# Target attention on eight cores: spreading softmax weights over the partitions from SBUF, one transfer for each user

## The diff under test

Groups 0 to 5 are spread by DMA from the rows in SBUF, one transfer for each user: its source is the one row, read 128 times, and its target that user's columns in `spread` on all partitions. The copy in DRAM and its semaphore are gone; what waited for that copy waits until the transfers of the group before last have landed. Group 5 is spread so too, and TensorE spreads group 6 alone. GpSimd and ScalarE pool pairs 57 to 59 instead of 52 to 55; VectorE pools 48 to 56, nine pairs, between the last steps and group 6's softmax, the first of them a step before its loop ends. Pair 60 alone goes by a late product, where 60 and 61 did. The early part of the output is stored ahead of group 5's transfers, and GpSimd normalises groups 4 and 5.

```diff
--- before.py
+++ after.py
 
 GROUPS = (16, 12, 12, 8, 8, 4, 4)
 
-SPREAD_BY_PE = 2
+LATE_GROUPS = 2
 
 QUADRANT = 32
 QUADRANTS = P // QUADRANT
-LATE_ROWS = 2 * SPREAD_BY_PE
+LATE_ROWS = 2
 FIRST_LATE_ROW = QUADRANT - LATE_ROWS
 
 MASKED_ROWS = 4
...
 TWO_POOLED = (29, 32, 35, 38, 51, 53, 55, 57)
 
 
-POOLED_BY_ACT = 4
-SUMMED_BETWEEN = 3
-BEHIND_LAST_MAXIMUM = 1
+POOLED_BY_ACT = 3
+SUMMED_AHEAD = 4
 
 EARLY_HIDDEN2_BY_DVE = 16
 ALSO_BY_DVE = ()
...
     GROUP_LAST = [GROUP_START[g] + GROUPS[g] - 1 for g in range(N_GROUPS)]
     CHUNK_START = [sum(CHUNKS[:c]) for c in range(len(CHUNKS))]
     GROUP_OF = [g for g in range(N_GROUPS) for _ in range(GROUPS[g])]
-    FIRST_BY_PE = N_GROUPS - SPREAD_BY_PE
-    FIRST_PAIR_BY_PE = GROUP_START[FIRST_BY_PE]
+    FIRST_LATE = N_GROUPS - LATE_GROUPS
+    FIRST_PAIR_BY_PE = GROUP_START[-1]
 
 
 
 
     BY_ACT = range(FIRST_PAIR_BY_PE - POOLED_BY_ACT, FIRST_PAIR_BY_PE)
     USERS_BY_ACT = range(2 * BY_ACT[0], 2 * FIRST_PAIR_BY_PE)
-    PRODUCT_PAIRS = (GROUP_START[-1], GROUP_START[-1] + 1)
+    PRODUCT_PAIRS = (GROUP_START[-1],)
     POOLED_BY_DVE = [p for p in range(N_PAIRS) if p not in BY_ACT and p not in PRODUCT_PAIRS]
 
+    WHOLE = (N_PAIRS - 1,)
     POOL_STEP = {}
     for p in POOLED_BY_DVE:
         g = GROUP_OF[p]
-        if g < FIRST_BY_PE - 1:
+        if g < FIRST_LATE - 1:
             soonest = max([GROUP_LAST[g] + LAG_POOL, *POOL_STEP.values()])
             at_once = 2 if soonest in TWO_POOLED or soonest >= N_PAIRS else 1
             full = sum(step == soonest for step in POOL_STEP.values()) >= at_once
             POOL_STEP[p] = soonest + full
-    LAST_SPREAD = [p for p in POOLED_BY_DVE if GROUP_OF[p] == FIRST_BY_PE - 1]
+    POOL_STEP[GROUP_START[FIRST_LATE - 1]] = WHOLE[0] + LAG_SPLIT1 - 1
+    LAST_SPREAD = [p for p in POOLED_BY_DVE if GROUP_OF[p] == FIRST_LATE - 1 and p not in POOL_STEP]
 
     SCORE_STEP = {g: GROUP_LAST[g] + LAG_SCORE for g in range(N_GROUPS - 1)}
     LATE_SOFTMAX_STEP = N_PAIRS + 1
...
         denominator = sb("denominator", [P, 1])
         spread = sb("spread", [P, SPREAD_BUFS, 2 * max(GROUPS) * ROW])
         pooled = sb("pooled", [P, n_users])
-        kept_dram = nc.dram_tensor("kept_dram", (n_users, ROW), F32, kind="Internal").ap()
 
         layer1_ps = psum("layer1_ps", [P, LAYER1_BUFS, HALVES, 512])
         second_ps = psum("second_ps", [P, LAYER2_BUFS + 1, 512])
...
 
             if g == N_GROUPS - 1:
                 return layer1_ps[:, :, :, LATE_INVERSES].rearrange("p a h r -> p r (a h)")
-            if g == FIRST_BY_PE:
-                rows = layer1_ps[:, :, :, 0:2 * ROW].rearrange("p a h n -> p (a h) n")
-                return rows.rearrange("p q (r n) -> p r q n", r=2)[:, :, :, N_KEYS]
             rows = spread[:, g % SPREAD_BUFS, 0:2 * GROUPS[g] * ROW]
             return rows.rearrange("p (a s n) -> p a s n", s=2, n=ROW)[:, :, :, N_KEYS]
+
+        def users_per_part(g):
+            return 2 * GROUPS[g] // SPREAD_PARTS
+
+        def wait_part(eng, g, part):
+
+            landed = sum(users_per_part(other) for other in range(g % SPREAD_BUFS, g + 1, SPREAD_BUFS))
+            eng.wait_ge(spread_loaded[g % SPREAD_BUFS][part], 16 * landed)
+
+        def wait_kept_free(eng, g):
+
+            if g >= 2:
+                for part in range(SPREAD_PARTS):
+                    wait_part(eng, g - 2, part)
 
         def wait_spread(eng, pair):
 
             g = GROUP_OF[pair]
             part, at = divmod(pair - GROUP_START[g], GROUPS[g] // SPREAD_PARTS)
             if at == 0 or (pair in BY_ACT) != (pair - 1 in BY_ACT):
-                eng.wait_ge(spread_loaded[g % SPREAD_BUFS][part], 16 * (g // SPREAD_BUFS + 1))
+                wait_part(eng, g, part)
 
         def place(user):
 
             row, q = divmod(user, QUADRANTS)
             return q, row
 
+        def to_all_partitions(user):
+
+            q, row = place(user)
+            weights_of_user = kept[QUADRANT * q + row:QUADRANT * q + row + 1, GROUP_OF[user // 2] % 2]
+            (step, n), element = weights_of_user.ap
+            return bass.AP(weights_of_user.tensor, weights_of_user.offset, [[step, n], [0, P], list(element)])
+
         def users_of(g):
 
             return range(2 * GROUP_START[g], 2 * GROUP_LAST[g] + 2)
...
         def late_row(user, n):
 
             row, q = divmod(user - 2 * FIRST_PAIR_BY_PE, QUADRANTS)
-            if row < 2:
-                return layer1_banks[q][:, row * ROW:row * ROW + n]
-            return (second_banks if row == 2 else layer1_banks)[q][:, 0:n]
+            return (second_banks if row == 0 else layer1_banks)[q][:, 0:n]
 
         def by_quadrant(users_of_dram):
 
...
                 s = g % SPREAD_BUFS
 
                 sp.wait_ge(inverse_done, g + 1)
-                first_user, n_rows = 2 * GROUP_START[g], 2 * GROUPS[g] // QUADRANTS
-                rows = by_quadrant(kept_dram[first_user:first_user + 2 * GROUPS[g]])
-                for q in range(QUADRANTS):
-                    at = QUADRANT * q + first_user // QUADRANTS
-                    sp.dma_start(rows[q], kept[at:at + n_rows, g % 2]).then_inc(kept_written, 16)
-
-                sp.wait_ge(kept_written, 16 * QUADRANTS * (g + 1))
-
                 wait(sp, normalised, g - SPREAD_BUFS + 1)
-                n = 2 * GROUPS[g] // SPREAD_PARTS
-                for part in range(SPREAD_PARTS):
-                    part_user = first_user + part * n
-                    row = kept_dram[part_user:part_user + n].rearrange("(o a) n -> o (a n)", o=1)
-                    sp.dma_start(spread[:, s, part * n * ROW:(part + 1) * n * ROW], row.to_broadcast([P, n * ROW])
-                                 ).then_inc(spread_loaded[s][part], 16)
+                for user in users_of(g):
+                    part, at = (user - users_of(g)[0]) // users_per_part(g), (user - users_of(g)[0]) * ROW
+                    sp.dma_start(spread[:, s, at:at + ROW], to_all_partitions(user)).then_inc(spread_loaded[s][part], 16)
+
+            def store_early():
+                sp.wait_ge(normalised, FIRST_LATE - 1)
+                sp.dma_start(out[:, 0:2 * EARLY_PAIRS], pooled[:, 0:2 * EARLY_PAIRS]).then_inc(out_stored, 16)
 
             sp.dma_start(first_sb[:, H1:3 * H1], first[:, H1:3 * H1]).then_inc(key_halves_loaded, 16)
             sp.dma_start(first_sb[:, 3 * H1:], first[:, 3 * H1:]).then_inc(weights1_loaded, 16)
...
             for c in range(FIRST_CHUNKS + 1, CHUNKS_BEFORE_SPREADS):
                 load_keys(c)
             for g in range(N_GROUPS):
-                if g < FIRST_BY_PE:
+                if g == FIRST_LATE:
+                    store_early()
+                if g < N_GROUPS - 1:
                     spread_by_dma(g)
 
                 first_chunk = CHUNKS_BEFORE_SPREADS + g * CHUNKS_PER_SPREAD
                 for c in range(first_chunk, min(first_chunk + CHUNKS_PER_SPREAD, len(CHUNKS))):
                     load_keys(c)
 
-            sp.wait_ge(normalised, FIRST_BY_PE - 1)
-            sp.dma_start(out[:, 0:2 * EARLY_PAIRS], pooled[:, 0:2 * EARLY_PAIRS]).then_inc(out_stored, 16)
-            sp.wait_ge(normalised_by_pool, 1)
-            sp.wait_ge(normalised, N_GROUPS - 1)
+            sp.wait_ge(normalised_by_pool, LATE_GROUPS)
+            sp.wait_ge(normalised, N_GROUPS - LATE_GROUPS)
             sp.dma_start(out[:, 2 * EARLY_PAIRS:], pooled[:, 2 * EARLY_PAIRS:]).then_inc(out_stored, 16)
 
             sp.wait_ge(out_stored, 16 * 2)
...
                                         ).then_inc(products_done, 1)
 
             pool.wait_ge(mask_weights_ready, QUADRANTS * MASKED_ROWS)
-            pool.wait_ge(pooled_done, sum(p < FIRST_PAIR_BY_PE for p in POOLED_BY_DVE))
+            def normalise(g):
+
+                pool.wait_ge(pooled_done, sum(p <= GROUP_LAST[g] for p in POOLED_BY_DVE))
+                of_group = pooled[:, 2 * GROUP_START[g]:2 * GROUP_LAST[g] + 2].rearrange("p (a b) -> p a b", b=2)
+                nc.gpsimd.tensor_tensor(of_group, of_group, inverses_of(g), ALU.mult).then_inc(normalised_by_pool, 1)
+
+            normalise(FIRST_LATE - 1)
+            pool.wait_ge(normalised_by_pool, 1)
             for pair in BY_ACT:
                 products(pair)
-
-            g = FIRST_BY_PE - 1
+            pool.wait_ge(products_done, len(BY_ACT))
             pool.wait_ge(pooled_by_act, len(USERS_BY_ACT))
-            of_group = pooled[:, 2 * GROUP_START[g]:2 * GROUP_LAST[g] + 2].rearrange("p (a b) -> p a b", b=2)
-            nc.gpsimd.tensor_tensor(of_group, of_group, inverses_of(g), ALU.mult).then_inc(normalised_by_pool, 1)
-
+            normalise(FIRST_LATE)
 
         @block.scalar
         def _(act):
...
 
             def late_exponentials(g):
 
-                act.wait_ge(kept_written, 16 * QUADRANTS * (g - 1))
+                wait_kept_free(act, g)
                 act.wait_ge(minus_top_done, g + 1)
-                top, at = minus_top[:, g % 2:g % 2 + 1], g - FIRST_BY_PE
```

(83 more changed lines are left out.)

## What the kernel has to compute

```python
def _L0_rec_ref(query, keys, mask, W1, b1, W2, b2, W3, b3):
    q = query[:, None, :]                       # 1024 users, 200 keys each, D = 128
    qe = jnp.broadcast_to(q, keys.shape)
    att_in = jnp.concatenate([qe, keys, qe - keys, qe * keys], axis=-1)
    h = jax.nn.relu(att_in @ W1 + b1)           # 512 -> 256
    h = jax.nn.relu(h @ W2 + b2)                # 256 -> 128
    scores = (h @ W3 + b3)[..., 0]
    mask_bool = mask > 0
    scores = jnp.where(mask_bool, scores, jnp.float32(-10000.0))
    probs = jax.nn.softmax(scores, axis=-1) * mask_bool.astype(scores.dtype)
    denom = probs.sum(axis=-1, keepdims=True)
    probs = jnp.where(denom > 0, probs / jnp.maximum(denom, 1e-12), jnp.zeros_like(probs))
    user_interest = jnp.einsum('bn,bnd->bd', probs, keys)
    return user_interest
```

## Where the time went without the edit

| what | before |
|---|---|
| time, median of 2 runs | 203.71 us (194.82 and 212.61) |
| the profiled execution's own time | 193.6 us |
| its span on the slowest core (2) | 191.8 us |
| spans of the cores | 187.3 to 191.8 us |
| TensorE busy | 186.6 us, 97% |
| VectorE busy | 167.3 us, 87% |
| ScalarE busy | 166.8 us, 87% |
| GpSimd busy | 11.4 us, 6% |
| DMA queue 1, share of 16 engines | 48.4%, 7328 packets, 25.62 MB |
| output store of 16 KB, issue to landing | 1.4 us |

### Profiler output for the unedited kernel

The page is one execution under the profiler, slowest core; times in us unless marked ns, Lnnn a source line. Parts: engine busy times, 40 slices in busy tenths (PEclk is TensorE's granted clock), DMA queues, the critical chain, the costliest instruction groups (busy, mean ns, idle before and its releaser), DMA issues.

```text
span 191.8 us, 3951 instructions; the slowest of 8 cores (187.3 to 191.8 us)
## 1 busy us (share of the span) xinstructions
PE 186.6 (97%) x1236; PEld 178.6 (93%) x1236; DVE 167.3 (87%) x499; ACT 166.8 (87%) x409; POOL 11.4 (6%) x75
## 2 busy tenths in 40 slices
PE   7999999999999999999999999999999999999991
PEld 7899999999988999998999999799997999999861
DVE  2699778899996879998899998799997999998795
ACT  3199877999995999999699989889996999989865
POOL 8700000000000000000000000000000000000070
PEclk9998888999999999899999889999988999999998
DMA  6899997000000599435069950008995065004810
GB/s 133 242 306 318 308 314 269 0 3 0 0 3 1 158 254 237 105 115 168 10 154 241 251 216 2 0 4 149 230 265 220 6 129 214 3 2 69 256 34 7
DMA packets 7350, 25.88 MB, mean 135 GB/s; under 512 B 1584, under 2 KB 2720, under 8 KB 7328
## 3 DMA queue, kind: packets, MB, share of 16 engines
q1 hardware_dynamic: 7328, 25.62, 48.4%
HBM read 25.46 MB, written 0.16 MB: 134 GB/s over the span
## 4 chain that ended last, share of the span: by engine, by line
PE 92%; DMA 3%; ACT 2%; DVE 0%; SPq 0%; issue 0%; ACTq 0%
PE layer_ps L908 47%; PE second_ps L927 37%; PE second_ps L965 6%; DMA keys<-keys_t 3%; ACT spread L565 1%; PE second_ps L938 1%; PE second_ps L908 1%; PE layer_ps L992 0%; DVE layer_ps L787 0%; ACT second_ps L572 0%; ACT kept L580 0%; PE second_ps L893 0%; ACT hidden L552 0%; SPq L422 0%; SPq L421 0%
## 5 line engine op out<-in xcount | busy, mean ns | idle before, releaser
L908 PE MATMUL layer_ps<-keys,user_weights 128*128 128x200 f32 x504 | 100.3, 344 | 0.3 <-DMA keys<-keys_t 0.3
L534 ACT ACTIVATE hidden<-layer_ps,biases 128x200 f32<-128x200 f32 x250 | 89.8, 486 | 6.0 <-PE layer_ps L908 5.3
L908 PEld LDWEIGHTS layer_ps<-keys,user_weights 128*128 128x128 f32 x504 | 90.5, 197 | 2.3 <-issue 1.7
L682 DVE TENSOR_TENSOR hidden_low<-hidden,hidden_high 128x800 fp32r<-128x800 f32 x63 | 62.4, 990 | 5.1 <-ACT hidden_high L543 4.8
L543 ACT CAST hidden_high<-hidden 128x800 fp32r<-128x800 f32 x62 | 57.8, 932 | 0.7
L663 DVE SCALAR_TENSOR_TENSOR user_weights<-first_sb,key_weights 128x256 f32<-128x256 f32 x128 | 56.0, 481 | 1.9 <-PE layer_ps L908 1.8
L927 PE MATMUL second_ps<-hidden_high,w_high 128*128 128x400 f32 x126 | 53.6, 425 | 0.0
L927 PE MATMUL second_ps<-hidden_high,w_low 128*128 128x400 f32 x126 | 44.4, 352 | 0.0
L927 PE MATMUL second_ps<-hidden_low,w_high 128*128 128x400 f32 x126 | 44.3, 351 | 0.0
L787 DVE SCALAR_TENSOR_TENSOR spread<-keys,spread 128x200 f32<-128x200 f32 x104 | 33.0, 365 | 0.0
L558 ACT ACTIVATE hidden<-second_ps,second_sb 128x400 f32<-128x400 f32 x47 | 32.1, 684 | 0.3 <-PE second_ps L927 0.3
(11 more groups left out here) (70 smaller groups left out, 63.8 us busy)
## 6 DMA issues: line engine op xcount, KB each, us to landing
keys<-keys_t SPq DMA_DIRECT2D x15, 800.0 KB, 12.8
spread<-kept_dram SPq DMA_DIRECT2D x8, 603.0 KB, 9.2
spread<-kept_dram SPq DMA_DIRECT2D x4, 804.0 KB, 9.4
spread<-kept_dram SPq DMA_DIRECT2D x8, 402.0 KB, 7.4
keys<-keys_t SPq DMA_DIRECT2D x4, 200.0 KB, 5.0
first_sb<-first SPq DMA_DIRECT2D x1, 256.0 KB, 2.9
first_sb<-first SPq DMA_DIRECT2D x1, 192.0 KB, 2.9
second_sb<-second SPq DMA_DIRECT2D x1, 129.5 KB, 5.0
```

The source lines that it names most:

```text
L534: last = nc.scalar.activation(hidden1[:, b, h, users(s)], layer1_bank(pair, h)[:, users(s)], ACT.Relu, bias=biases[:, h, user:user + 1])
L682: nc.vector.tensor_tensor(hidden1_low[:, b], hidden1[:, pair % HIDDEN1_BUFS], hidden1_high[:, b].bitcast(F32), ALU.subtract).then_inc(low1 ...
L908: last = nc.tensor.matmul(layer1_bank(pair, h)[:, users(s)], user_weights[:, b, s, h * P:(h + 1) * P], keys[:, pair % KEY_BUFS, users(s)], ...
```

## Timing with the edit

Run time went up by 105.2%.

The changed kernel takes 397.84 us (median of 11 runs, 395.85 to 400.32); the kernel before, beside it, 194.79 us. The ratio is 2.052, with a 95% interval of 2.043 to 2.061. The time is more than doubled. (The 203.71 us given above for the kernel before is the median of two runs, one of which, 212.61 us, fell in a slower state; 194.79 us is the median of ten.)

What follows compares the result with a forecast made beforehand. The prediction took TensorE, busy for 97% of the span, as the bound; with early groups free and the tail between 0.8 us shorter and 0.5 us longer, about 194.8 us before became a forecast of 194.5 us, range 191.5 to 203.0.

Steps and rivals of the forecast that it cites:

- the price of one transfer: Group 5's spread in the tail: eight transfers at 0.43 us of issue each, with some 2 us to land.
- The slack ahead of the tail: Groups 0 to 4, ahead of the last pairs: the new route costs nothing as long as it keeps its pace.
- The rival: Spread transfers: 128 reads from one partition; at 1.5 us each group 5 lands 8 to 9 us late, about 204 us; slower 0.29.
- the 128 short packets: Spread transfers: each user's 804 bytes go in 128 short packets instead of long rows from DRAM; no price known.
- The chance given to slower: Whole kernel: slower by over 2% had chance 0.29, against 0.64 within 2% and 0.07 faster by over 2%.
- The slowest case: Spread at 1.5 us a user instead of 0.43: group 5 lands 8 to 9 us late, time about 204 us.
- 318 GB/s as a rate of the broadcasts from DRAM: Old spreading route: one transfer brought four to eight users in long rows from DRAM, at up to 318 GB/s.
- The tail: After the last scores: VectorE's chain about 0.8 us sooner, group 5's new chain eating it; 0.8 us shorter to 0.5 us longer.
- the 1 us that was forecast: TensorE's tail: without 16 spreading matmuls of 0.96 us, the last scores and VectorE's maximum come about 1 us sooner.

## Looking back

### Why the prediction was wrong

**The step that failed: the price of one transfer.** The prediction took a user's transfer at 0.43 us, which is what an issue lasted in the kernel before, and let it land some 2 us later. That was the issue time of transfers that read DRAM, and it was used for the last spread group alone; for all the groups ahead of it the prediction put the cost at nothing as long as the transfers kept their pace, without a price for that pace. In the changed kernel an issue lasted 2.70 us in the median, and the 120 together 306.8 us; their 12.35 MB at the measured 40 GB/s come to 309 us. The kernel went from 194.79 to 397.84 us because its whole stretch from 61 us on became bound by these transfers.

**The main cause, shown: every copy of a user's row is read through one narrow way out of SBUF.** On another chip, where the kernel before took 211.42 us, four kernels were run in which the same 120 transfers read from somewhere else. With the same transfers, packets and targets but each partition reading its own row, the kernel took 213.83 us, a ratio of 1.011. With each user's row read 128 times from DRAM, the stores to DRAM and the wait for them put back, it took 222.52 us, a ratio of 1.052. Neither short packets nor the number of transfers explains a factor of two. With four source partitions in rotation the distance decided:

| source partitions, in turn | rate | median issue | kernel | ratio to before, same chip |
|---|---|---|---|---|
| 0, 1, 2, 3 | 26 GB/s | 3.99 us | 551.58 us | 2.61 |
| four that are 32 apart (the change, on the result's chip) | 40 GB/s | 2.70 us | 397.84 us | 2.05 |
| 0, 4, 8, 12 | 65 GB/s | 1.54 us | 273.52 us | 1.29 |
| each partition its own row | 155 GB/s | 0.60 us | 213.83 us | 1.01 |

In the change four successive users read the partitions r, 32 + r, 64 + r and 96 + r. The kernels with 0 to 3 and with 0, 4, 8, 12 ran once each.

The Trainium skill, SBUF — State Buffer, section Door 1: The DMA port swizzle, says that groups of partitions share a port for transfers: 0 to 3 and 32 to 35 one, 64 to 67 and 96 to 99 another, 4 to 7 the next, each at about 27 GB/s. By that map the rows of the table read through one, two, four and all ports. The runs agree as far as 26 GB/s for one and more with each further port; two gave 40 and four 65, which is less than the sum, and the measured rates decide. That partitions 32 apart share a way and those 64 apart do not is the page's map; no run here separated the two. Why the rates fall short of the sum was not tried; that transfers on one queue overlap only in part would fit, and is not shown.

**The slack ahead of the tail was real, but far too small for that price.** The prediction held that in the first groups the new route costs nothing as long as it keeps its pace. With each partition reading its own row VectorE stood in front of a spread once, for 1.30 us, so the condition was the right one; in the changed kernel it wasn't met. A pair's two spreads took 2 x 2.6 = 5.2 us, while TensorE went through a pair in about 2.5 us in the tail of the kernel before:

```profile
173.44 1.51 PE L908 MATMUL layer_ps<-keys,user_weights 128*128 128x200 f32 x8
...
175.88 1.51 PE L908 MATMUL layer_ps<-keys,user_weights 128*128 128x200 f32 x8
```

Over the whole kernel before it was 3.0 us (191.8 us for 64 pairs). So the spreads, not TensorE, set the pace of all groups. VectorE stood 197.4 us in front of them; since it works in order, its split of the hidden layer came late too, and TensorE waited 102.0 us for that. Key chunks queue behind the spreads as well: TensorE waited 21.3 us for keys.

**The rival was named, and its size was missed.** "Every user's 804 bytes are read 128 times from one partition" was the right suspicion, joined to a wrong one, the 128 short packets (with own rows the same packets took 0.60 us an issue). It was given 1.5 us a transfer and charged to group 5 alone, which made 204 us. The real price was 2.6 us, and it had to be charged to all six groups: 120 x 2.6 = 312 us, already more than the old span. The chance given to slower, 0.29, rested on that, and the range ended at 203.0 us, below the 204 us of this very case. The slowest case wanted a sum over the whole kernel, and got one over its tail. A run shows what 1.5 us a transfer really does: with the sources on partitions 0, 4, 8 and 12 the median issue was 1.54 us, and the kernel took 62 us longer than the kernel before (273.52 against 211.42 us), not 9.

The prediction also gave 318 GB/s as a rate of the broadcasts from DRAM, as the text ahead of it does. The slice with 318 GB/s lies within the first 20 us, while keys were loaded and before any spread (the first is issued at 63.64 us); a broadcast spread alone, from 68 to 72 us, moved 257 GB/s (us, busy us of each engine, granted clock, DMA share, GB/s):

```profile
68.00:72.00 4.00, 4.00 (x25) 4.00 (x24) 2.98 (x5) 4.00 (x12) 0.00 (x0) 1.00 1.01 257
```

At that rate a user's 102,912 bytes take 0.40 us, so this slip alone would not have changed the forecast.

**The tail: no change was forecast even at full rate, between 0.8 us shorter and 0.5 us longer.** With own rows the kernel was 1.1% longer, about 2.4 us, so this term was mis-sized too. The last maximum did come sooner against group 5's weights, 3.08 us behind them where it was 4.18 us before, in keeping with the 1 us that was forecast from the spreading left out on TensorE. But from its start to the issue of the output's store it took 8.66 us, against 4.65 us in the trace of the kernel before. The trace of that run points to the issues: 0.63 us each in group 4 and 0.87 us in group 5, not 0.43, so group 5's eight lasted 6.96 us instead of 3.4. VectorE waited 1.30 us for pair 56 behind the last maximum, and the output's store was issued only after GpSimd and ScalarE had done pair 59. That these issues are the whole of the 1.1% was not tested.

### What to carry to other kernels

Price a broadcast by its source: divide all the bytes it writes, copies included, by the rate of the path that the source lies on, and sum that over the whole kernel before looking at the tail. Here one SBUF row spread over 128 partitions cost 2.6 us a piece against about 0.5 us from DRAM, so dropping the way over DRAM removed some 2 us of latency for each group and made 309 us of transfers, in a kernel of 195 us. If rows must come from SBUF, mind which partitions are read one after another: with the same traffic 0, 4, 8 and 12 in turn took 273.52 us and 0 to 3 in turn 551.58 us. A large distance alone doesn't do it: the change read partitions 32 apart and moved 40 GB/s, less than the 65 GB/s of partitions 4 apart.

### What the runs showed of the hardware

- A repeated read from SBUF is limited near its source: 26 GB/s from partitions 0 to 3 and 65 GB/s from 0, 4, 8 and 12, though each kernel reads four partitions in turn. The DMA engines show as busy meanwhile (share 0.77 and 0.80), so their busy share tells little of what they move; in the kernel with own rows a share of 0.49 moved 155 GB/s.
- The same 804-byte row read 128 times from DRAM ran at 205 GB/s, against 40 GB/s from SBUF in the changed kernel.
- In the changed kernel the granted clock was lower where TensorE waited: it was 0.5 from 366 to 378 us (the 1.2 GHz level), where TensorE was busy 1.72 of 12 us. Its 504 layer-1 matmuls took 110.4 us in all, against 100.3 us before, and its busy time rose from 186.6 to 219.7 us. These 33 us did not set the time: TensorE still stood idle for 45% of the span.
